# Four attention layers on eight cores: the launch's group norm in one go, a V projection among the row terms, and two score places for the last pair

**Profiler page.** The page is one execution under the profiler, slowest core; times in us unless marked ns, Lnnn a source line. Parts: engine busy times, 40 slices in busy tenths (PEclk is TensorE's granted clock), DMA queues, the critical chain, the costliest instruction groups (busy, mean ns, idle before and its releaser), DMA issues. The chain is left out here.

```text
span 1600.9 us, 22256 instructions; the slowest of 8 cores (1596.3 to 1600.9 us)
## 1 busy us (share of the span) xinstructions
PE 1529.2 (96%) x8380; PEld 1167.5 (73%) x8380; DVE 881.8 (55%) x1536; ACT 818.5 (51%) x1434; POOL 552.6 (35%) x500
## 2 busy tenths in 40 slices
PE   4999899999999999999999999999999999899997
PEld 4887677775777777777677876777776677778775
DVE  6346774624555565556646355666566756734442
ACT  2256772338565555556623456656566724544441
POOL 0365761120443343334312244344444321033220
PEclk9999999999999999999999999999999999999999
DMA  4510004320000000000042110000000022301002
GB/s 122 138 30 1 1 1 145 106 60 11 20 11 10 11 13 19 11 1 1 1 145 102 50 30 11 11 21 11 11 11 1 1 83 66 109 20 31 21 10 60
DMA packets 21065, 60.72 MB, mean 38 GB/s; under 512 B 3008, under 2 KB 4032, under 8 KB 20832
## 3 DMA queue, kind: packets, MB, share of 16 engines
q1 hardware_dynamic: 17808, 51.70, 10.9%
q10 hardware_dynamic: 3152, 7.61, 1.3%
HBM read 52.22 MB, written 7.08 MB: 37 GB/s over the span
## 5 line engine op out<-in xcount | busy, mean ns | idle before, releaser
L1456 POOL TENSOR_SCALAR probs<-probs,rinv 128x1024 f32<-128x1024 f32 (+2 forms) x312 | 297.9, 957 | 561.9 <-DVE rinv L1294 561.3
L1289 DVE TENSOR_REDUCE negmax<-scb 128x1 f32<-128x1024 f32 (+2 forms) x312 | 313.2, 1004 | 162.4 <-PE scb L660 134.8
L1002 ACT ACTIVATE probs<-scb,negmax 128x1024 f32<-128x1024 f32 (+2 forms) x312 | 294.1, 943 | 141.9 <-DVE negmax L1289 140.6
L680 PE MATMUL ptb<-ident,probs 128*128 128x128 f32 x1992 | 273.2, 274 | 22.7 <-DVE turned L1304 14.5
L680 PEld LDWEIGHTS ptb<-ident,probs 128*128 128x128 f32 x1992 | 232.1, 140 | 68.0 <-POOL probs L1456 21.3
L1414 POOL TENSOR_TENSOR wlow<-wraw,whigh 128x768 fp32r<-128x768 f32 x76 | 143.0, 1882 | 388.7 <-ACT whigh L847 388.7
L995 ACT ACTIVATE turned<-ptb 128x512 f32<-128x512 f32 (+2 forms) x264 | 150.7, 571 | 187.4 <-PE ptb L680 185.6
L723 PE MATMUL pvb<-turned,vop 128*64 128x256 f32 (+3 forms) x1386 | 225.5, 466 | 0.8 <-DVE turned L1304 0.8
L1304 DVE COPY turned<-ptb 128x512 f32<-128x512 f32 (+2 forms) x264 | 172.1, 652 | 5.5 <-PE ptb L680 4.8
L723 PEld LDWEIGHTS pvb<-turned,vop 128*64 128x64 f32 x1386 | 104.5, 136 | 89.2 <-issue 71.1
L443 PE MATMUL pjb<-xh,whigh 128*128 128x512 f32 x348 | 150.6, 433 | 2.4 <-ACT vt L887 1.4
(11 more groups left out here) (171 smaller groups left out, 2335.3 us busy)
## 6 DMA issues: line engine op xcount, KB each, us to landing
wraw<-wq_in SPq DMA_DIRECT2D x24, 384.0 KB, 3.9
wraw<-wo_in SPq DMA_DIRECT2D x24, 384.0 KB, 3.7
wraw<-wk_in SPq DMA_DIRECT2D x20, 384.0 KB, 3.1
wraw<-wv_in SPq DMA_DIRECT2D x20, 384.0 KB, 3.2
x_mid<-x ACTq DMA_DIRECT2D x12, 512.0 KB, 5.2
probs<-x_mid SPq DMA_DIRECT2D x12, 512.0 KB, 4.9
x<-xT_in SPq DMA_DIRECT2D x6, 512.0 KB, 10.5
x<-mask_in SPq DMA_DIRECT2D x6, 512.0 KB, 6.9
```

What stands on the lines that cost most here:

```text
L680: mm = pe.transpose(bank_of(kind, g, b, slice(at, at + P)), prob[:, i * P:(i + 1) * P], ident[:])
L1002: act.activation(prob_of(kind, g, t), score_of(kind, g, t), ACT.Exp, bias=negmax[:, g % COLS:g % COLS + 1], accum_out=rsum[:, g % COLS:g % ...
L1289: dve.tensor_reduce(negmax[:, g % COLS:g % COLS + 1], score_of(kind, g, t), AX.X, ALU.max, negate=True).then_inc(S["max_done"], 1)
L1456: pool.tensor_scalar(prob, prob, rinv[:, g % COLS:g % COLS + 1], 1.0, ALU.mult, ALU.mult) \
```

**Starting point.**

- time, median of 3 runs: 1602.83 us (1601.75 to 1647.47)
- the profiled execution: its own time, its span on the slowest core: 1602.7 us, 1600.9 us
- spans of the 8 cores: 1596.3 to 1600.9 us
- TensorE busy: 1529.2 us, 96% of the span
- VectorE, ScalarE, GpSimd busy: 881.8, 818.5, 552.6 us
- first product of a projection starts: 25.85 us
- eight groups of row terms in the last layer: 1390.20 to 1400.9 us
- first, second, fourth score of the last pair start: 1554.21, 1560.08, 1568.77 us
- wait of the second and of the fourth of them for an exponential: 0.39 us each
- exponential of a 1024-wide tile, mean: 0.94 us
- last pair's values end, span ends: 1578.7, 1600.9 us
- a 128x512 product, one starting after another: 0.43 us from 1401.90 to 1407.2, 0.23 us from 1407.5
- TensorE busy in 1400 to 1420, 1540 to 1560, 1560 to 1580: 19.00, 16.95, 15.91 of 20 us
- granted clock in the same stretches: 0.83, 0.91, 1.00

**Computes.**

```python
def layer(x, attend): return x + attend(group_norm(x))      # 32 groups, eps 1e-5

# x: (2, 32, 32, 768), float32
x = x + L0(_gn(x))   # 7x7 neighbourhood attention, 12 query heads, 4 key heads
x = x + L1(_gn(x))   # dense attention over 1024 tokens, relative position terms
x = x + L2(_gn(x))   # dense attention
x = x + L3(_gn(x))   # dense attention, relative position terms

# L3, per image
qkv = x @ w_qkv + b_qkv                                      # 12 heads of 64
attn = einsum('bqd,bkd->bqk', q, k) * scale
attn = attn + bias_h[..., :, None] + bias_w[..., None, :]    # the row terms: q by rel_pos_h, q by rel_pos_w
out = softmax(attn) @ v
return out @ w_proj + b_proj
```

**Modification.** Three edits. At the launch VectorE runs the first half's norm stages without statistics between them, the statistics of chunks 3, 4 and 5 come later, and TensorE's second-half stages stand at other places among the first products; ScalarE splits the second weight block after the first chunk and not after the second, and the one-hot table is loaded from the sync engine's queue behind x, not from ScalarE's. In the last layer the V of the second pair is projected between the groups of row terms, in the banks pvb and pjb, and is left out of the first two steps. The last pair's scores alternate between two places, banks 0 and 1 and banks 2 and 3.

```diff
+LAST_PAIR3 = TILES[2] - 2 * HT[2]
...
-            at = 2 * (g % SCORES[kind])
+            at = 2 * (g % SCORES[kind]) if g < LAST_PAIR3 or kind < 2 else 2 * (g % 2)
...
             parameters(units[0])
+            sp.dma_start(probs[D:P, 0, :], onehot_in).then_inc(const_in, 16)
...
-                    stages = {3: (0,), 4: (1,), 6: (2,), 7: (3,)} if u.layer else {0: (0, 1), 2: (2,), 4: (3,)}
+                    stages = {3: (0,), 4: (1,), 6: (2,), 7: (3,)} if u.layer else {2: (0,), 4: (1,), 6: (2,), 8: (3,)}
...
                     for g in range(OWN_ROWS):
                         rel_own_row(g)
+                        for at in range(3 * g // 2, 3 * (g + 1) // 2):
+                            v_part(1, *divmod(at, CH), setup_bank(2 + at // CH))
...
-                            if f.v[h][c] != j:
+                            if f.v[h][c] != j or (kind == 2 and n == 1):
                                 continue
...
-                    pe.wait_ge(S["exp_done"], u.at("exp_done", g + 1 - SCORES[kind]))
+                    ahead = 2 if kind == 2 and g > LAST_PAIR3 else SCORES[kind]
+                    if kind == 2 and g == LAST_PAIR3 + 1:
+
+                        pe.wait_ge(S["v_done"], u.at("v_done", 2 * PAIRS))
+                        pe.wait_ge(S["k_low"], u.at("k_low", 4 * PAIRS))
+                    pe.wait_ge(S["exp_done"], u.at("exp_done", g + 1 - ahead))
...
-            for dst, src in ((ident[:], ident_in), (own[:], own_in), (probs[D:P, 0, :], onehot_in)):
+            for dst, src in ((ident[:], ident_in), (own[:], own_in)):
...
-                if c == 1:
+                if c == 0:
                     split_high(units[0], 1)
...
+                        if g == 4:
+                            vt_read(1, 0, setup_bank(2))
...
                     for k in range(3):
                         set_high(k)
+                    vt_read(1, 1, setup_bank(3))
+                    split_high(u, u.place("v", 2))
...
-                        if f.v[h][-1] == j:
+                        if f.v[h][-1] == j and not (kind == 2 and n == 1):
...
-            norm(first, 0, 0)
-            stats_in(3, 0)
-            norm(first, 0, 1)
-            stats_in(3, 1)
-            stats_in(4, 0)
-            norm(first, 0, 2)
-            stats_in(4, 1)
-            norm(first, 0, 3)
-            stats_in(5, 0)
+            for stage in range(4):
+                norm(first, 0, stage)
+            for h in range(2):
+                stats_in(3, h)
             norm(first, 0, 4)
-            stats_in(5, 1)
             norm(first, 0, 5)
+            plain(first, 0)
+            for h in range(2):
+                stats_in(4, h)
+            rest(first, 0)
+            plain(first, 1)
+            for h in range(2):
+                stats_in(5, h)
             norm(first, 1, 0)
-            plain(first, 0)
+            rest(first, 1)
             norm(first, 1, 1)
-            plain(first, 1)
-            rest(first, 0)
+            plain(first, 2)
             norm(first, 1, 2)
-            plain(first, 2)
-            norm(first, 1, 3)
-            rest(first, 1)
-            norm(first, 1, 4)
             rest(first, 2)
-            norm(first, 1, 5)
+            for stage in range(3, 6):
+                norm(first, 1, stage)
             second_half(first)
```

**Predicted.** The change acts on VectorE's chain at the launch and TensorE's order in the last layer; elsewhere TensorE is 96% busy. -1.0 + 2.0 - 2.0 = -1.0 us on 1602.8 gives 1601.8 us, range 1598 to 1605.

**Effect.** The edit cost 0.92% of the run time.

The changed kernel took 1626.37 us (median of 22 runs, 1608.18 to 1787.92) against 1602.82 us before (22 runs); the ratio is 1.0092, with a 95% interval of 1.0066 to 1.0118. It is slower, by about 1%. The profiled execution took 1610.11 us, its longest span 1608.3 us on core 2.

The account below looks back on a forecast made before the run.

Parts of the forecast that it names:

- +2.0 us among the row terms: Last layer: moving V returns 2.6 us of clock but exposes waits, +1.2 us by sum; counted +2.0 us for clock risk.
- -1.0 us at the launch: Launch: first product 3 to 4 us earlier, most lost to a wait after the third chunk; -1.0 us.
- -2.0 us in the last pair: Last pair's scores: two places remove the third's 1.83 us and fourth's 0.39 us waits, tail unchanged; -2.0 us.

Follow-up runs that it names:

- the row edit alone: Only the second pair's V moved among the last layer's row terms, against the kernel before: +6.9 us (6.2 to 7.7); ratio 1.0061 (1.0007 to 1.0115).

**Why the prediction was wrong.**

I forecast 1601.8 us, 1.0 us less, as -1.0 at the launch, +2.0 among the row terms and -2.0 in the last pair. The ratio is 1.0092 (1.0066 to 1.0118); on cores at the full clock the change cost 8.1 us.

**The main cause** is the move of the second pair's V to a place ahead of the first score: with that edit alone the kernel lost 6.9 us. Half of V had run beneath the first exponential, where TensorE had nothing else to do. Moved ahead, it costs its own time there, and TensorE waits 3.89 us at its old place. A kernel in which only V's other half was moved lost 3.8 us, so that 3.2 of the 6.9 hang on the half beneath the exponential, and 3.8 come with the half that was only mixed with the row terms. How the loss divides follows the clock. From the first row term to the third score, cores whose granted clock was 1.00 for all of the row terms took 30.1 us with one half moved (three cores) and 35.1 with both (six cores), against a mean of 29.1 before: there the mixed half costs 1.0 us and the half beneath the exponential 5.0. But with one half moved it took 2.2 us more than before on a core that read 0.50 for the first half of the row terms, and 5.8 more on two that read 0.50 from early in them to their end. Why it falls there on some cores and not on others stays open.

**The step "+2.0 us among the row terms"** had the right waits and the wrong sizes. I said TensorE would wait 0.9 us for the split queries and about 4 us for the second score; it waited 0.85 and 3.89. I missed two things. First, I priced V at 36 products of 0.23 us, 8.2 us. Eight groups of row terms took 10.70 us before (1390.20 to 1400.90), and with V between them 21.26 us (1394.89 to 1416.15, the end of the last product), so V cost 10.6 us. In the trace after, a group with three products behind it takes 2.31 us, where a group alone takes 1.31 and the products 0.69: going over from one kind to the other and back costs 0.3 us, eight times. With V in two blocks, and so six such changes fewer, the one core at the full clock was faster by 2.0 us beside the wait that the block also covered. The Trainium skill, TensorEngine Tiling (Array Packing), section Key Properties, has a rule for it: "Changing tiling mode (not just tile) drains the TensorE". The row terms use 64 rows by 32 columns of the array and the products all of it, and the trace agrees, with 0.3 us for going over and back. Second, of the possible 2.6 us for the clock after the long wait I counted less than a third; the clock did fall, to 0.73 in the five microseconds around it, and from the second to the third score it took 1.9 us longer. I also let the clock give 2.6 us back among the rows. It did stay at 1.00 there on core 2, but the price of the changes ate that. (The wait of 1.00 us that I named was not what had lowered it before: on core 2 the granted clock read 0.50 from 1390 us on, among the row terms and 8 us ahead of that wait.) From the first row term to the third score the changed kernel took 6.1 us more than before, where I had counted 2.0; the changes (2.4) and the clock (1.1 beyond what I gave it) are most of the difference.

**The step "-1.0 us at the launch"** had the wrong sign: with the launch edit alone the kernel lost 3.7 us. "The first product comes 3 to 4 us earlier" was right (3.7 us), though not the 0.5 us in it for the one-hot table's load: the first group sum started at 12.3 to 12.4 us on the mean of the cores in the kernels with the load moved, and at 12.3 to 12.7 in those without. That a wait would stand after the third chunk was right too (1.7 us). "The second half's normalisation ends half a microsecond to one earlier" was wrong: on the mean of the cores its shift came at 37.71 us, and at 34.97 before, and the fourth chunk's products, which wait for it, started 2.5 us later. The sum had no term for products that stay at their wider spacing for longer, nor for a wait among the first of them. In the changed kernel 12 to 20 of the first 36 products stood 0.43 us apart and not 0.23, and 7 to 11 before. The run of products is now broken: after six of them TensorE waits 0.82 us for statistics that VectorE has not finished, partly because a normalisation of 0.81 us took 2.32 us, overlapping a GpSimd split that itself took 2.76 and not 1.8. The Trainium skill, SBUF — State Buffer, section Who interferes with whom, puts such a pair down to a port that VectorE and GpSimd share and that one holds to the exclusion of the other. These rows agree: the split started 0.13 us behind a VectorE subtraction and ended about 1 us late, and the normalisation, started before the split was over, ended 0.6 us behind it. Each stage of the norm that stands behind products is then late with them. Putting the stages three groups earlier shortened the norm by 2.2 us and gained nothing, for more products were wide; in that kernel the fourth chunk started 13.7 us after the first product on the one core with only 6 wide products, and 18.7 on one with 23. So the spacing decides much of the launch, and the two new waits, 2.5 us together, much of the rest: a core of the kernel with the launch edit alone that had only 6 wide products still needed 15.3 us, where the cores of before needed 11.3 to 12.4. That the 0.82 us wait is what puts the narrow spacing off was not isolated: in the kernel with the earlier stages all cores had it, and on four of them the narrow spacing came right behind it, to be lost again on three.

**The step "-2.0 us in the last pair"** was right: alone it gave -2.4 us, and all waits between the pair's scores went, as read from their releasers. The 2.8 us that the traces show there for the whole change are in part luck with the clock, which read 1.00 to the end of the pair on four cores after and on one before; between cores at 1.00 it is 2.1 us (12.98 to 10.91).

**What stays open.** The ratio of the runs, 1.0092, is larger than the 0.5% of the undisturbed cores, because pairs of cores at a lowered clock set the time of 13 of the 22 runs after. The kernel before has such runs too: 5 of the 22 beside them took 1617 us or more, and in two other series a pair was lowered in 12 of 25 and 11 of 19 runs. With the row edit alone one pair had a granted clock of 0.81 from 1430 to 1570 us, through most of the last layer; with the last pair's edit alone, and in two other kernels, a pair was at 0.79 to 0.81 from 260 to 410 us. Whether the row edit brings the first kind about was not tested.

**What to carry to other kernels.**

Before moving work out of a loop to make room in it, look at what it hid: here the products beneath a chain of maximum, table load and exponential cost nothing, and the same products ahead of the chain cost their full time. Price mixed work by the switch and not only by its products, here 0.3 us for each change between 64x32 row terms and 128x128 products. An earlier start can be lost again behind it, here 3.7 us of it and 2.5 more: read from the trace when the products reach their narrow spacing and where they wait, and count the time at which the last of them is done, not the start.

**What was not expected of the hardware.**

- At the launch the products stood 0.43 us apart for up to 17 us (core 4 with the earlier stages, 22.57 to 39.87) while the granted clock of the same windows read 1.00; in the last layer the same spacing came with 0.50. The spacing of equal products is the safer reading.
- TensorE's granted clock read 0.50 in four stretches of 5 us, in three of which it was busy for all of the 5.00 us, with row terms and products mixed (core 3 with V's first half moved, 1390 to 1410 us). Being busy did not keep it up.
- The row terms of 96 columns do not show the clock: on core 2 of the kernel before they started 0.16 us apart before the granted clock fell to 0.50 (at about 1390 us) and after it. What the lower level costs there is paid by the 128x512 products behind them.
- A wait of 1.83 us was followed by products at 0.23 us and one of 1.54 us, after row terms, by products at 0.43 us. The length of the wait alone does not tell which comes.
- Two cores of a pair share the lowered clock: 0.979 and 0.978 (the row edit alone), or 0.977 and 0.974 (the last pair's edit alone), with all the others at 0.99 or more.
